# Three of the four bits of a 16-point sign transform, from butterflies on VectorE to products with a constant sign matrix on TensorE

### Which function is being tuned?

```
xn = layer_norm(x, norm1)                      # over the 192 channels of a token
xw = get_window(xn)                            # (b, 12, 12, 16*192): 16 positions of a 4x4 window
wf = einsum('ijk,jde->idke', SED_TABLE, w_sed) # SED_TABLE[i, j, i^j] = +1 or -1, else 0
xw = xw @ wf                                   # out[k] = sum_i sign(i,k) * x[i] @ w[i^k]
y  = gelu(reverse_window(xw)) @ proj_w + proj_b
x  = x + y
x  = x + fc2(gelu(fc1(layer_norm(x, norm2))))
```

### Which lines change?

`forward_transform` keeps only the butterflies of bit 1 (4 of its 16 VectorE instructions of 96x1152 elements). The other three bits are taken while the tokens are transposed. Two of them are positions in a window's column, that is, partitions before the transposition, and the third is the parity of the image column. So beside each pair's transposes, which still write `cw` (the corrections read it), TensorE multiplies the same normed tokens by `walsh`, a 96x96 block matrix of 4x4 signs, or by its negative: for each half of the channels and for sum and difference, the two columns accumulate into one PSUM region, 8 matmuls more for each pair of columns. ScalarE copies them into `wa` (two copies more for each pair), and the remaining butterflies go from `wa` to `yw`. Transposes and sign products alternate over the same four PSUM banks, so that a pair of columns now waits for the copies of two pairs before, not four. The tables of due times have new values, and `ADDED` is (19, 11, 24, 10, 24, 0) where it was (19, 11, 11, 16, 24, 8).

```
--- before.py
+++ after.py
@@ -274,7 +274,7 @@
              w_xp=[128, ND, R + 2 * NS], w_dt=[R, DI], vec192=[96, 2, 2], w1=[96, 2, 48], bn=[48, 4],
              b2=[96, 2, 4], fc1b=[128, 1], fc2v=[128, 2], fc2b=[1, 1],
              m1=[96, 2, FF], m1b=[128, NF], m2=[128, NF, C], rows=[96, 5, C], lnv=[96, 6, 2], f1=[96, 2, FF], f1b=[128, NF],
-             f2=[128, NF, C], proj=[98, 2, C], flip=[96, 1], row_f=[98, 96], row_i=[96, 96], col_f=[96, 96], col_i=[96, 96], ident=[128, 128])
+             f2=[128, NF, C], proj=[98, 2, C], flip=[96, 1], row_f=[98, 96], row_i=[96, 96], col_f=[96, 96], col_i=[96, 96], ident=[128, 128], walsh=[96, 2, 96])
 CONV_B, D_PAR, LN_G, LN_B, DT_B = range(5)
 N1G, N1B, M2B, PROJ_B, F2B = range(5)
 N2G, N2B, L3N1G, L3N1B, L3N2G, L3N2B = range(6)
@@ -1121,7 +1121,7 @@
     if add_bias is not None:
         ready["biased"] = (biased, 4)
     if to_channels:
-        ready["channels"] = (copied, half * (1 if windows is None else 2))
+        ready["channels"] = (copied, half * (1 if windows is None else 4))
     if store is not None:
         ready["stored"] = (stored, 16)
 
@@ -1175,13 +1175,14 @@
         if windows is not None:
             for n in range(half):
                 yield .26 + .05 * n
-                act.wait_ge(tr, n + 1)
                 bw, iw = divmod(2 * n, WIN)
-                for kc in range(2):
-                    to = windows[:, kc, :, :].rearrange("p (r w) (b t) -> p w r b t", w=WIN, b=WH // WIN)
-                    nc.scalar.activation(to[:, iw:iw + 2, :, bw, :],
-                                         k.P[0:96, n % 4, kc * C:kc * C + C].rearrange("p (w t r) -> p w r t", w=2, r=WIN),
-                                         ACT.Copy).then_inc(copied, 1)
+                for h, held in enumerate((windows, k.wa)):
+                    act.wait_ge(tr, 2 * n + h + 1)
+                    for kc in range(2):
+                        to = held[:, kc, :, :].rearrange("p (r w) (b t) -> p w r b t", w=WIN, b=WH // WIN)
+                        nc.scalar.activation(to[:, iw:iw + 2, :, bw, :],
+                                             k.P[0:96, (2 * n + h) % 4, kc * C:kc * C + C].rearrange("p (w t r) -> p w r t", w=2, r=WIN),
+                                             ACT.Copy).then_inc(copied, 1)
         if transposed is not None:
             for n in range(half):
                 yield .26 + .05 * n
@@ -1198,14 +1199,24 @@
         for n in range(half):
             yield .26 + .05 * n
             pe.wait_ge(norm, 2 * n + 2)
-            if n >= 4:
-                pe.wait_ge(copied, (n - 3) * (1 if windows is None else 2))
+            if windows is None and n >= 4:
+                pe.wait_ge(copied, n - 3)
+            if windows is not None and n >= 2:
+                pe.wait_ge(copied, 4 * (n - 1))
             for kc in range(2):
                 for w in range(2):
                     at = kc * C + w * 96
-                    last = nc.tensor.transpose(k.P[0:96, n % 4, at:at + 96], dst[:, 2 * n + w, kc * 96:kc * 96 + 96],
-                                               k.t["ident"][0:96, 0:96])
+                    last = nc.tensor.transpose(k.P[0:96, (n if windows is None else 2 * n) % 4, at:at + 96],
+                                               dst[:, 2 * n + w, kc * 96:kc * 96 + 96], k.t["ident"][0:96, 0:96])
             last.then_inc(tr, 1)
+            if windows is not None:
+                for kc in range(2):
+                    for odd in range(2):
+                        at = kc * C + odd * 96
+                        for w in range(2):
+                            last = nc.tensor.matmul(k.P[0:96, (2 * n + 1) % 4, at:at + 96], dst[:, 2 * n + w, kc * 96:kc * 96 + 96],
+                                                    k.t["walsh"][:, w * odd, :], start=w == 0, stop=w == 1)
+                last.then_inc(tr, 1)
 
     programs = dict(scalar=scalar, vector=vector)
     if g is not None:
@@ -1601,12 +1612,13 @@
     nc = k.nc
     done, loaded = k.sems(2)
     before = dict(ready)
-    ready["transformed"], ready["weights"] = (done, 16), (loaded, 16)
-    path = [k.cw, k.wa, k.yw, k.wa, k.yw]
+    ready["transformed"], ready["weights"] = (done, 4), (loaded, 16)
 
     def vector(dve):
         after(dve, before, "channels")
-        yield from transform(dve, nc.vector, path, HALVES, done, 0, 1)
+        for m, at in enumerate(HALVES):
+            yield .5 * m
+            butterflies(nc.vector, k.wa, k.yw, BITS[1], at, done)
 
     def sync(sp):
         yield 0
@@ -1778,20 +1790,20 @@
 
 
 SHARES = ((10.7, 19.2, 15, 24, 10, 24.6, 0),
-          (1.2, 85.3, 4.1),
-          (1.3, 26.6, 21.2, 10.5, 36.8, 2.4),
-          (1.1, 48.3, 10.6, 7.7, 41.8, 0.9),
+          (1.2, 87.2, 4.1),
+          (1.8, 26.6, 21.2, 10.4, 36.8, 2.4),
+          (1.1, 52.1, 12.8, 8.2, 41.8, 2.3),
           (0, 122.3, 47.9, 0),
           (0, 13.2, 129.3, 4.7))
-LAG = (0.034, 0.006, 0.041, 0.043, 0.088, 0.013)
-BEND = (-0.07, -0.61, 0.29, -0.62, -0.28, 0.34)
-SIDE = ((0, 45, 41.4, 6.5),
+LAG = (0.035, 0.035, 0.043, 0.033, 0.084, 0.009)
+BEND = (-0.07, -0.61, 0.08, -0.62, -0.28, 0.35)
+SIDE = ((0.1, 45, 41.4, 6.5),
         (0, 50.5, 48.2, 4.9),
-        (4.1, 48.1, 41.2, 2.7),
-        (9.6, 44.9, 50.8, 0),
+        (4.4, 48.1, 41.2, 2.5),
+        (9.6, 44.9, 50.8, 1.2),
         (1.2, 35.6, 50, 5.4),
-        (3.1, 48.2, 52, 4.6))
-ADDED = (19, 11, 11, 16, 24, 8)
+        (2.5, 48.2, 52, 4.6))
+ADDED = (19, 11, 24, 10, 24, 0)
 INSTANCE = (0.511, 0.662, 0.915)
 
 
@@ -1992,6 +2004,8 @@
     def chunks(w):
         return w.reshape(-1, 128, w.shape[-1]).transpose(1, 0, 2)
 
+    walsh = np.kron(np.eye(24), np.kron([[1, 1], [1, -1]], [[1, 1], [1, -1]]))
+    walsh = np.stack([walsh, -walsh], 1).astype(np.float32)
     row_f, row_i, col, spread1, spread2, ident = dft_constants()
     rows = [i[n] for n in ("L2_conv_n1_g", "L2_conv_n1_b", "L2_conv_mlp2_b", "L3_conv_proj_b", "L3_conv_fc2_b")]
     lnv = [v192(i[n]) for n in ("L2_conv_n2_g", "L2_conv_n2_b", "L3_conv_norm1_g", "L3_conv_norm1_b",
@@ -2020,7 +2034,7 @@
         out_w=halves(i["L0_conv_out_proj_w"]), fuse_w=halves(i["L0_conv_fuse_w"].reshape(C, C).T),
         fc1w=np.tile(i["L2_conv_fc1_w"].T.repeat(16, 0), (3, 1)),
         wsed=i["L3_conv_w_sed"].reshape(16, 2, 96, C).transpose(2, 1, 0, 3),
-        row_f=np.concatenate([row_f, np.zeros((1, 96), np.float32), (np.arange(96) % 48 == 0).astype(np.float32)[None]]), row_i=row_i, col_f=col, col_i=col.T, spread1=spread1, spread2=spread2, ident=ident)
+        row_f=np.concatenate([row_f, np.zeros((1, 96), np.float32), (np.arange(96) % 48 == 0).astype(np.float32)[None]]), row_i=row_i, col_f=col, col_i=col.T, spread1=spread1, spread2=spread2, ident=ident, walsh=walsh)
     out["flip"] = np.array([FLIP_IN[WIN * (h % WIN)] for h in range(H)] * 2, np.float32).reshape(96, 1)
     return {n: np.ascontiguousarray(v) for n, v in out.items()}
```

### What does the profiler show before the change?

The page is one execution under the profiler, slowest core; times in us unless marked ns, Lnnn a source line. Parts: engine busy times, 40 slices in busy tenths (PEclk is TensorE's granted clock), DMA queues, the critical chain, the costliest instruction groups (busy, mean ns, idle before and its releaser), DMA issues. The chain is left out here.

```text
span 8670.0 us, 82963 instructions
## 1 busy us (share of the span) xinstructions
PE 6972.5 (80%) x29716; PEld 4251.1 (49%) x29716; DVE 6738.3 (78%) x10055; ACT 4285.3 (49%) x6837; POOL 1064.7 (12%) x1262
## 2 busy tenths in 40 slices
PE   5787878888879788797787887788787977878779
PEld 3343335653457424663256533575245742566268
DVE  6999779877897868987799877987789786893041
ACT  2455564456544475355743565445654457533421
POOL 1111111111111111111111111111111111110000
PEclk7888889888889888898898888899888988888889
DMA  2222222122221212222212222212222221121110
GB/s 75 76 72 81 60 56 70 53 66 59 55 71 52 75 46 61 70 58 68 62 56 66 67 58 56 70 50 65 63 56 70 58 73 49 53 69 40 33 31 17
DMA packets 195302, 517.63 MB, mean 60 GB/s; under 512 B 16141, under 2 KB 75195, under 8 KB 189211
## 3 DMA queue, kind: packets, MB, share of 16 engines
q1 hardware_dynamic: 194876, 512.11, 22.0%
HBM read 434.20 MB, written 77.86 MB: 59 GB/s over the span
## 5 line engine op out<-in xcount | busy, mean ns | idle before, releaser
L754 DVE TENSOR_TENSOR_SCAN scan_work<-decay,state,scan_work 128x384 f32<-128x384 f32 x2304 | 2210.5, 1000 | 2.4
L792 PE MATMUL psum<-scan_work,ident 128*128 128x384 f32 x3378 | 1534.6, 568 | 531.7 <-DVE scan_work L739 326.4
L784 POOL COPY state<-scan_work 128x2 f32<-128x2 f32 x1152 | 1038.4, 901 | 6557.6 <-DVE scan_work L754 6557.6
L729 DVE TENSOR_TENSOR scan_work<-delta_u,b_and_c 128x768 f32<-128x768 f32 x1152 | 1090.8, 947 | 472.8 <-PE psum L792 299.0
L688 ACT ACTIVATE decay<-delta,A 128x384 f32<-128x384 f32 x2304 | 1206.0, 602 | 382.5 <-DVE scan_work L754 218.1
L792 PEld LDWEIGHTS psum<-scan_work,ident 128*128 128x128 f32 x3378 | 665.9, 215 | 1167.1 <-DVE scan_work L739 425.3
L734 DVE TENSOR_TENSOR scan_work<-scan_work,b_and_c 128x768 f32<-128x768 f32 x1152 | 1100.0, 955 | 39.5 <-POOL state L784 2.0
L198 ACT ACT_TABLE_LOAD x673 | 863.5, 1283 | 96.0 <-PEq L241 58.3
L1700 PE MATMUL psum<-arena 96*96 96x144 f32 x6016 | 791.0, 290 | 130.5 <-PEq L241 130.5
L1700 PEld LDWEIGHTS psum<-arena 96*96 96x96 f32 x6016 | 772.5, 166 | 198.8 <-issue 176.1
L1468 ACT ACTIVATE arena<-psum,fc1b 128x1104 f32<-128x1104 f32 (+1 forms) x400 | 472.9, 1182 | 344.3 <-PE psum L1434 343.2
(11 more groups left out here) (156 smaller groups left out, 8553.9 us busy)
## 6 DMA issues: line engine op xcount, KB each, us to landing
b_and_c<-bc_scratch SPq DMA_DIRECT2D x384, 768.0 KB, 5.2
arena<-w_hat_scratch SPq DMA_DIRECT2D x8, 2304.0 KB, 13.5
arena<-w_minus_scratch SPq DMA_DIRECT2D x40, 432.0 KB, 4.1
fused_scratch<-gates SPq DMA_DIRECT2D x48, 288.0 KB, 2.9
arena<-fused_scratch SPq DMA_DIRECT2D x8, 1728.0 KB, 10.0
arena<-in_x SPq DMA_DIRECT2D x8, 1728.0 KB, 13.5
spec_in_scratch<-arena SPq DMA_DIRECT2D x48, 288.0 KB, 3.8
arena<-spec_out_scratch SPq DMA_DIRECT2D x16, 864.0 KB, 10.1
```

The source lines that it names most:

```text
L729: nc.vector.tensor_tensor(k.hw[:, n % 3, :, :], piece.du[:, m, :].unsqueeze(1).to_broadcast([128, 2, TT]), k.bc[:, p % 2, 0, :, :], ALU.mu ...
L754: nc.vector.tensor_tensor_scan(k.hw[:, n % 3, sub, :], k.a[:, n % DEEP, sub, :], k.hw[:, n % 3, sub, :], k.state[:, at:at + 1], ALU.mult, ...
L784: nc.gpsimd.tensor_copy(k.state[:, m * NS + 2 * p:m * NS + 2 * p + 2], k.hw[:, n % 3, :, TT - 1]).then_inc(kept, 1)
L792: last = nc.tensor.matmul(piece.acc[m][:, 0:TT], k.t["ident"][:], k.hw[:, n % 3, sub, :], start=p == 0 and sub == 0, stop=p == NS // 2 - 1 ...
```

### What were the times without the change?

| | before |
|---|---|
| median of 3 runs | 8668.78 us (8659.77 to 8676.05) |
| the profiled execution | 8671.78 us, its span 8670.0 us |
| PE busy | 6972.5 us (80%), 29716 matmuls |
| DVE busy | 6738.3 us (78%), 10055 instructions |
| ACT busy | 4285.3 us (49%), 6837 instructions |
| POOL busy | 1064.7 us (12%), 1262 instructions |
| granted TensorE clock, mean | 0.869 of full speed |

### Faster or slower?

New time over old: 0.9922, so faster.

The kernel after takes 8597.07 us (median of 4 runs, 8589.59 to 8620.34), the kernel before 8667.23 us beside it; the ratio is 0.9922, 95% interval 0.9908 to 0.9935. That is 70 us less. The profiled execution took 8589.59 us, its span 8587.2 us, and that is 82.8 us less than the span before.

A forecast was written before the change was run, and what follows sets the result against it. The prediction took the fourth block as bound by VectorE. From 8669 us it took 77 us for that block in seven images and 7 us for the last image, about 8585 us, range 8530 to 8670.

The forecast's parts named there:

- The fourth block is bound by VectorE: Fourth block of each image: VectorE busy 171.65 of 180.7 us, TensorE only 126.59, so its barrier follows VectorE's list.
- 77 us from that block in seven images: Fourth block: about 170 us after the change, 11 us less in each of seven images, 77 us in all.
- 17 forecast: Fourth block, TensorE: 96 added products of 96 columns take 17 us, since twelve such transposes took 2.16 us.
- 7 of 18 us were written off for waits: Fourth block: VectorE and TensorE nearly equal, so they wait for each other more; 11 of 18 us remain as gain.
- 7 us less in the last image: Last image, without a scan: 15 us of butterflies lost, 8 us of copies gained, so 7 us less.
- gains 8 us of copies: Last image's chain: ScalarE's 24 added small copies lengthen it by 8 us.
- the chain loses 15 us of butterflies: Last image's chain: 12 butterflies removed from VectorE, 1.27 us each, shorten it by 15 us.
- as nought: Third block (6 us more on VectorE, 7.4 us fewer on TensorE), sixth the other way, and new due times: no effect.
- The rival that four PSUM banks shared by both kinds of products hold TensorE back: Sign products wait for ScalarE's copies, VectorE's scan for banks, third block turns VectorE-bound: about 8710 us; slower 0.14.
- The prediction's 0.18 us a product: Fourth block, TensorE: cost of each sign product, taken from twelve transposes in 2.16 us; 17 us for 96 products.

### Why was the prediction right in its number and only half in its reasons?

The forecast was 8585 us, the time is 8597 us. What was said and what the runs showed:

**The fourth block is bound by VectorE: right.** VectorE was busy 171.65 of 180.7 us there. With twelve of its 32 butterflies moved to TensorE and the old due times and additions kept, the seven blocks fell by 20.6 us; with the new due times and six additions fewer too, by 38.0 us.

**77 us from that block in seven images: mis-sized, it is 38.** The work was reckoned rightly: 18 us fewer on VectorE (171.9 to 153.9 us), 16.3 us of sign products by their starts for 17 forecast. But 7 of 18 us were written off for waits, and 12.6 of 18 were lost. The term that failed is that flat allowance. What makes it: TensorE does 12 pairs of 1.7 us nearly in a row, and the input projections of the scan's next piece stand in its list among the last of them. VectorE's convolution is next in its own list and waits 12.2 us, with scan work behind it: 10.8 us for its input, whose copy on ScalarE stands behind window copies that wait for TensorE, and 1.4 us more for the last window copy. With the sign products replaced by transposes (1.36 us of TensorE cut to 0.34 us a pair) that wait was 2.5 us and each block 10 us shorter, 164.1 us in the mean. The queue could be reckoned beforehand: TensorE's list and the length of the new run of work were both known.

**7 us less in the last image: wrong sign, it is 9.2 us more,** all in its fourth block (118.1 to 127.4 us). The step "gains 8 us of copies" took ScalarE for the pace of the transposition. TensorE is the pace: from the first normed token to the start of the butterflies went 8.8 us before and 24.7 us after, 15.9 us more, and with transposes in the place of the sign products the block was 10.6 us shorter. And "the chain loses 15 us of butterflies" forgot what ran behind them: the load of the transformed weights, which starts when the last window copy is done. It was hidden by 20.4 us of butterflies and stands 7.7 us past the 5.2 us that are left. So 15.9 - 15.2 + 7.7 and 0.8 of slower products make 9.2 us. With three quarters of that load started earlier the block fell by 8.9 us.

**The third block and the new due times "as nought": right for the third block, wrong for the first and fifth.** The seven third blocks took 1.5 us less with 13 additions more in each. But the first block gave 36.8 us and the fifth 14.0, without any of the work in them changed, and that made up for the 39 us missing in the fourth and the 16 in the last image. The prediction put the new due times at nothing without a reason, and clock in the unchanged blocks had no term in it. The number came out through errors that cancel; that is luck.

**The main cause of the 70 us** is thus in two near halves. One is the work taken from the engine that bound the fourth block: 38.0 us of the profiled 82.8, less 9.2 in the last image. Of the 38.0, 20.6 came with the moved work alone, the rest only with due times made for it. The clock rose in that block too, from 0.81 to 0.89, and how much of the 38.0 is due to that was not isolated. The other half is TensorE's clock in blocks that the change hardly touched: the first, 36.8 us, and the fifth, 14.0. In a first block the same 500 matmuls are busy about 153 us at a mean clock of 0.81 and 144 us at 0.88, and the block takes 197 or 188 us. Before, four of seven were slow (194.6 to 197.6 us); after, all were 186.7 to 189.1. In the fifth place two of the seven took 162.7 us before, at a clock of 0.93 and 0.94; after, none took over 157.7, at 0.96.

A first block's time goes with how long the clock is at its lower level late in it, in all 56 first blocks beside a scan of the eight kernels traced, by their clock records. With 6.9 to 13.1 us at the lower level after the block's 145th us, a block took 186.2 to 190.7 us; with 20.2 or 20.3, 192.5 to 194.0; with 27.0 or more, 194.3 to 198.9 (blocks with a pause of 3.35 us at their start are taken less that pause).

The gain is real but fragile. With two numbers of the first block's due times put back, which swaps a few neighbours, the kernel took 8645 us, ratio 0.9986, and the block was at 197.5 us in five of seven images. Yet the order does not settle it either. The new order of the first block ran in five kernels: its seven blocks took 1317.0 us in the kernel after, and 1339.2, 1337.4 and 1340.9 where only other blocks differed from it. With 3.35 us of useless work put at each block's start they took 1360.9, which is 1337.4 without these pauses, and from 186.7 to 197.8 us each. The old order ran in three and took 1353.8, 1363.5 and 1368.0. In these traces, one execution each, every kernel with the new order has shorter first blocks than any with the old, by 13 us at the least; the even 188.2 us of the kernel after came with none of the others and is luck. The moved work alone (old due times) gave a ratio of 0.9988, the new due times alone 1.0016, both 0.9922: the two do not add up, since the fourth block wants due times made for its work (1236.6 us with the old, 1219.2 us with the new) and the first block's clock turns on small shifts.

A stretch of a slow first block of the kernel before, from 150 us to 180 us after its start, and then the rest of that block:

```profile
3054.60:3084.60 30.00, 27.04 (x96) 8.01 (x96) 11.85 (x14) 17.45 (x19) 0.87 (x2) 0.54 0.07 26
3084.60:3101.60 17.00, 10.50 (x64) 3.17 (x62) 1.23 (x2) 11.29 (x16) 0.00 (x0) 1.00 0.00 1
```

and the same stretches of a first block of the kernel after:

```profile
5059.80:5089.80 30.00, 23.97 (x137) 7.16 (x134) 10.85 (x14) 20.55 (x23) 0.87 (x2) 0.89 0.06 12
5089.80:5098.00 8.20, 2.84 (x12) 1.05 (x12) 0.00 (x0) 6.63 (x12) 0.00 (x0) 0.95 0.00 1
```

In 30 us TensorE did 96 instructions at 0.54 and 137 at 0.89. Nothing covers that loss: VectorE is busy only 12 of the 30 us there, and the block ends with TensorE and ScalarE in turn.

What stays open is what decides whether the clock falls at that place. That it differs between blocks with one and the same list is shown; which order or time avoids it was not tried, and the fifth block's 14 us were not isolated (with the moved work and the old due times it gave 9.2, with the new due times alone 19.5). ScalarE has two table loads fewer in the new order of the first block, but they are not what the slow blocks cost: with the old order, and so with these loads, the fast blocks took 186.2 to 190.6 us. The rival that four PSUM banks shared by both kinds of products hold TensorE back has no support: neither the transposes nor the sign products waited for a bank in the fourth block, and the sign products' idle time was 0.0 us.

### What carries over to other kernels?

When work moves to an engine with free time, look at what stands behind it in that engine's list: a run of 20 us in one piece stops every other engine that waits for something queued after it, though the busy times still fit. Look also at what the removed work used to hide; here a weight load came out from behind the butterflies. And compare each repeated block of a trace with its twins before crediting a gain to the work that moved: where a block's instructions did not change and its clock did, the gain may be gone with the next edit.

### What did the hardware show that was not expected?

The clock fell to its lower level (1.2 of 2.4 GHz, granted 0.50) in a stretch where TensorE was almost always busy, and stayed there. Just before and in the fall, in a slow first block of the kernel before, then near its end:

```profile
3052.60:3054.60 2.00, 1.41 (x8) 0.31 (x6) 1.92 (x4) 1.45 (x2) 1.30 (x1) 1.00 0.09 25
3054.60:3056.60 2.00, 1.29 (x12) 0.46 (x12) 2.00 (x3) 1.00 (x2) 0.00 (x0) 1.00 0.49 194
3056.60:3058.60 2.00, 2.00 (x13) 1.15 (x8) 1.06 (x2) 1.06 (x2) 0.43 (x1) 0.63 0.58 197
3058.60:3060.60 2.00, 2.00 (x10) 0.20 (x6) 0.00 (x0) 1.79 (x3) 0.00 (x0) 0.50 0.01 3
...
3080.60:3082.60 2.00, 2.00 (x12) 0.70 (x12) 0.00 (x0) 0.27 (x2) 0.00 (x0) 0.50 0.00 0
3082.60:3084.60 2.00, 2.00 (x8) 0.50 (x2) 0.00 (x0) 1.09 (x1) 0.00 (x0) 0.55 0.00 0
```

TensorE was busy without a gap in the 6 us before these rows, was idle for 1.29 us in one piece ahead of the fall, waiting for a ScalarE activation, was then busy in 27.04 of 30 us, and had full clock again only at the end of that stretch. The page "TensorE: Matmul & The Clock Gate" of the Trainium skill (Part 1) has the clock fall after idleness and return under sustained activity. Here only that one short gap stands before the fall, and the clock stayed low for 27 us of nearly unbroken work; the second half above all does not fit as told, and the measurement decides.

At a granted clock of 1.00 the sign products are recorded as two instructions each and by their starts take 170 ns (1.36 us for eight), where a transpose of the same 96 columns is one of 85 ns (0.34 us for four). The Trainium skill's page "FP8 and Floating Point Precision" (TensorE Precision Notes) says that true FP32 makes four passes through the array; an estimate by it is 4 x 96 columns at 2.4 GHz, 160 ns, and the trace agrees within 10 ns. The prediction's 0.18 us a product was taken from transposes at a granted clock of 0.50, and was right by luck: at full clock the product takes twice a transpose's time.
